# Output steps between the last turns, a first norm tile by tile, and a weight rounded inside the first slots

### Which function is being tuned?

```python
h = layernorm(x) * ln1_s + ln1_b
q, k, v = split(h @ w_qkv + b_qkv)                       # self_q, self_k, self_v
x = x + attention(q, k, v, ltor_mask) @ w_ao + b_ao      # 16 heads of 32; self_out
h = layernorm(x) * ln2_s + ln2_b
q = h @ w_q + b_q                                        # cross_q
k, v = split(ctx @ w_kv + b_kv)                          # cross_k, cross_v
x = x + attention(q, k, v, cross_mask) @ w_co + b_co     # cross_out
h = layernorm(x) * ln3_s + ln3_b
x = x + gelu(h @ w1 + b1) @ w2 + b2                      # w1_0.., w2_0..
q, k, v = x @ Wq.T, ctx @ Wk.T, ctx @ Wv.T               # last_q, last_k, last_v
out = x + alpha * softmax(q @ k.T / sqrt(512)) @ v @ Wo.T
```

### What does the change do?

The first norm takes its statistics, root, reciprocal and scaling tile by tile, and TensorE turns each tile as it is there, with spare transposes of the identity ahead, between and behind (`keep_up`). self_k is rounded by ScalarE between its steps instead of by VectorE. cross_v is rounded in the first two slots instead of ahead of the away tiles. In the drain, 9 of the 12 steps of cross_out's second tile stand between the last turns, the last rows are turned amid last_v's fourth tile, and ScalarE, VectorE and GpSimd get their work in a matching order.

```diff
--- before.py
+++ after.py
@@ -63,7 +63,7 @@
          ("cross_v", 0, 6), ("self_out", 0, 7), ("cross_v", 1, 6), ("rows", 0, 6), ("cross_v", 2, 7),
          ("cross_q", 0, 6), ("turned_q", 0, 6), ("cross_v", 3, 7), ("self_out", 1, 6),
          ("last_k", 0, 7), ("rows", 1, 7), ("last_k", 1, 6), ("cross_q", 1, 7), ("turned_q", 1, 7), ("last_k", 2, 6),
-         ("last_k", 3, 7), ("cross_out", 0, 6), ("last_v", 0, 7), ("last_v", 1, 6), ("rows", 2, 7), ("cross_out", 1, 0),
+         ("last_k", 3, 7), ("cross_out", 0, 6), ("last_v", 0, 7), ("rows", 2, 7), ("cross_out", 1, 0), ("last_v", 1, 6),
          ("last_v", 2, 1), ("last_v", 3, 2), ("rows", 3, 3)]
 ORDER += [("hidden", m, 6 + m % 2) for m in range(M)]
 ORDER += [("last_q", g, 6 + g % 2) for g in range(G)] + [("last_ctx", c, 6 + c % 2) for c in range(C)]
@@ -373,13 +373,13 @@
             both("last_v", 3)
             power_of(2)
             cut_contexts(12)
-            add_bias(2, 0)
             both("w1_0", 0)
             both("w1_0", 1)
             cut_contexts(13)
+            add_bias(2, 0)
+            cut_contexts(14)
             both("w1_0", 2)
             both("w1_0", 3)
-            cut_contexts(14)
             power_of(3)
             add_bias(2, 1)
             rests("w2_0")
@@ -563,7 +563,10 @@
 
             def after_fourth(s):
 
-                if s == 2:
+                if s < 2:
+                    round_chunk("cross_v", 2 * s)
+                    round_chunk("cross_v", 2 * s + 1)
+                elif s == 2:
                     round_keys("cross_k", 2)
                 elif s == 4:
                     make_away(CROSS, 0)
@@ -581,16 +584,18 @@
 
             act.wait_ge(eps_set, 1)
             load_table(ACT.Sqrt)
-            act.wait_ge(stat, 2 * KT)
-            act.activation(std[:, 0:KT], mv[:, 0:KT, 1], ACT.Sqrt, bias=eps[:, 0:1]).then_inc(std_done, 1)
-            load_table(ACT.Exp)
+            for t in range(KT):
+                act.wait_ge(stat, 2 * (t + 1))
+                act.activation(std[:, t:t + 1], mv[:, t, 1:2], ACT.Sqrt, bias=eps[:, 0:1]).then_inc(std_done, 1)
             act.wait_ge(cols_in, 16)
             for c in range(C):
+                round_chunk("self_k", c)
                 act.wait_ge(x_turned, c + 1)
                 act.activation(full1[:, c], norm_bank(c), ACT.Identity, bias=column("ln1_b", c),
                                scale=column("ln1_s", c)).then_inc(x_full, 1)
                 act.wait_ge(x_full, c + 1)
                 act.activation(xT1[:, HI, c], full1[:, c], ACT.Copy).then_inc(x_hi, 1)
+            load_table(ACT.Exp)
             round_block("self_v")
             for g in range(G):
                 round_product("self_k", g, S, keys[SELF][:, g, HI], column("self_k", g))
@@ -598,7 +603,6 @@
             round_block("cross_k")
             for g in range(G):
                 round_product("self_q", g, R, queries[:, g, HI], column("self_q", g))
-            round_block("cross_v")
             act.wait_ge(far_set, 1)
             make_away(SELF, 0)
             make_away(SELF, 1)
@@ -628,12 +632,11 @@
             take_scales(SLOTS - 2)
             exponent(u + 1)
             take(u)
+            exponent(u + 2)
             take(u + 1)
-            exponent(u + 2)
             exponent(u + 3)
             take(u + 2)
             take(u + 3)
-            round_values(1)
             take_scales(SLOTS - 1)
 
             act.wait_ge(ctx_done, SLOTS)
@@ -641,6 +644,7 @@
             act.activation(queries[:, G - 1, HI, tokens(QT - 1)], scaled[:, (SLOTS - 1) % 2], ACT.Copy).then_inc(ctx_hi, 1)
             round_rows(2)
             load_table(ACT.Gelu_apprx_tanh)
+            round_values(1)
             round_block("w2_0")
             round_values(2)
             round_rows(3)
@@ -739,7 +743,7 @@
             def normalise(n):
 
                 dve.wait_ge(centred, n + 1)
-                dve.wait_ge(std_done, n + 2)
+                dve.wait_ge(std_done, KT + n + 1)
                 dve.scalar_tensor_tensor(xh2[:], xh2[:], rstd[:, 0:1], norm_b[:], ALU.mult, ALU.add).then_inc(normed, 1)
 
             def rest_of_rows(n):
@@ -856,30 +860,37 @@
 
             dve.memset(eps[:], EPS).then_inc(eps_set, 1)
             dve.memset(far[:], 10000.0).then_inc(far_set, 1)
-            order = [("stats", 0)]
-            for t in range(1, KT):
-                order += [("stats", t), ("moments", t - 1)]
-            order.append(("moments", KT - 1))
-            for what, t in order:
-                if what == "stats":
-                    dve.wait_ge(x_in[t], 16)
-                    dve.bn_stats(stats[:, t, :], xr[:, t] if t < QT else xh1[:, t]).then_inc(stat, 1)
-                else:
-                    dve.wait_ge(stat, order.index(("stats", t)) + 1)
-                    dve.bn_aggr(mv[:, t, :], stats[:, t, :]).then_inc(stat, 1)
-            dve.wait_ge(std_done, 1)
-            dve.reciprocal(rstd[:], std[:]).then_inc(inv_set, 1)
-            dve.wait_ge(inv_set, 1)
-            for t in range(KT):
+            def row_moments(t):
+
+                dve.wait_ge(x_in[t], 16)
+                dve.bn_stats(stats[:, t, :], xr[:, t] if t < QT else xh1[:, t]).then_inc(stat, 1)
+                dve.wait_ge(stat, 2 * t + 1)
+                dve.bn_aggr(mv[:, t, :], stats[:, t, :]).then_inc(stat, 1)
+
+            def first_normalise(t):
+
+                dve.wait_ge(std_done, t + 1)
+                dve.reciprocal(rstd[:, t:t + 1], std[:, t:t + 1]).then_inc(inv_set, 1)
+                dve.wait_ge(inv_set, t + 1)
                 dve.tensor_scalar(xh1[:, t], xr[:, t] if t < QT else xh1[:, t], mv[:, t, 0:1], rstd[:, t:t + 1],
                                   ALU.subtract, ALU.mult).then_inc(normed, 1)
-            for c in range(C):
-                round_chunk("self_k", c)
-            for c in range(C):
+
+            def cut_rows(c):
+
                 dve.wait_ge(x_hi, c + 1)
                 dve.tensor_tensor(xT1[:, LO, c], full1[:, c], xT1[:, HI, c].bitcast(F32), ALU.subtract).then_inc(x_cut, 1)
+
+            row_moments(0)
+            for t in range(1, KT):
+                row_moments(t)
+                first_normalise(t - 1)
+            first_normalise(KT - 1)
+            for c in range(C):
+                cut_rows(c)
+                if c:
+                    rest_of_chunk("self_q", c - 1)
                 round_chunk("self_q", c)
-                rest_of_chunk("self_q", c)
+            rest_of_chunk("self_q", C - 1)
             dve.wait_ge(cols_in, 16)
             for g in range(G):
                 rest_of_product("self_k", g, S, keys[SELF][:, g, LO], keys[SELF][:, g, HI], column("self_k", g))
@@ -912,13 +923,12 @@
             add_away(u)
             apply_mask(u + 2)
             add_away(u + 1)
+            apply_mask(u + 3)
             scale_contexts(SLOTS - 2)
-            apply_mask(u + 3)
             add_away(u + 2)
             add_away(u + 3)
             rest_of_values(0)
             invert(SLOTS - 1)
-            rest_of_values(1)
             scale_contexts(SLOTS - 1)
 
             dve.wait_ge(ctx_hi, SLOTS)
@@ -929,6 +939,7 @@
             moments(3)
             centre(3)
             normalise(3)
+            rest_of_values(1)
             rest_of_values(2)
             rest_of_rows(3)
             rest_of_values(3)
@@ -1015,6 +1026,10 @@
 
                 blk = BLOCKS.index(name)
                 free_bank(name, t)
+                if (name, t) == ("cross_out", 1):
+                    pe.wait_ge(added, UNITS - 3)
+                elif (name, t) == ("last_v", 2):
+                    pe.wait_ge(added, UNITS)
                 if name == "cross_q":
                     pe.wait_ge(x_cut, C + t + 1)
                 for i, (c, hl, r) in enumerate(PIECES):
@@ -1164,11 +1179,20 @@
                 mm.then_inc(ctx_made, 1)
 
             pe.wait_ge(ident_set, 1)
-            pe.wait_ge(normed, KT)
-            for c in range(C):
-                for t in range(KT):
+            def keep_up(times):
+
+                for _ in range(times):
+                    pe.transpose(ps[:, 6, 0:P], ident[:], ident[:])
+
+            pe.wait_ge(x_in[1], 16)
+            for t in range(KT):
+                keep_up(KEEP_UP if t == 0 else KEEP_UP // 2)
+                pe.wait_ge(normed, t + 1)
+                for c in range(C):
                     mm = pe.transpose(norm_bank(c)[:, t * P:(t + 1) * P], xh1[:, t, c * P:(c + 1) * P], ident[:])
-                mm.then_inc(x_turned, 1)
+                    if t == KT - 1:
+                        mm.then_inc(x_turned, 1)
+            keep_up(2 * KEEP_UP)
             for i, (c, hl, r) in enumerate(PIECES):
                 if i % len(PASSES) == 0:
 
@@ -1208,17 +1232,25 @@
             fill(3)
             turn(UNITS - 4)
             turn(UNITS - 3)
-            all_of(rest)
+            output = rows_by_features("cross_out", 1, ctx_tile)
+            all_of(islice(output, 4))
             turn(UNITS - 2)
```

(15 more changed lines are left out.)

### Where does the old version spend its time?

The page is one execution under the profiler, slowest core; times in us unless marked ns, Lnnn a source line. Parts: engine busy times, 40 slices in busy tenths (PEclk is TensorE's granted clock), DMA queues, the critical chain, the costliest instruction groups (busy, mean ns, idle before and its releaser), DMA issues.

```text
span 261.7 us, 5396 instructions; the slowest of 8 cores (258.7 to 261.7 us)
## 1 busy us (share of the span) xinstructions
PE 239.0 (91%) x2008; PEld 192.6 (74%) x2008; DVE 177.0 (68%) x393; ACT 159.0 (61%) x348; POOL 126.1 (48%) x185
## 2 busy tenths in 40 slices
PE   0099998999999999999999999989699999999995
PEld 0087885778777767766677777768698998879795
DVE  1679708768877987689977798926594957642422
ACT  2273557678768767698676787866464445661420
POOL 1099699955158233354965721874842250070000
PEclk9999999999999999999999999999999999999999
DMA  5973898092610400104604040013076444000002
GB/s 72 341 270 103 263 270 249 18 321 38 193 40 3 163 1 3 41 3 149 122 12 163 4 162 3 0 23 141 13 250 220 164 160 160 1 3 0 0 3 80
DMA packets 6074, 27.63 MB, mean 106 GB/s; under 512 B 800, under 2 KB 1056, under 8 KB 3360
## 3 DMA queue, kind: packets, MB, share of 16 engines
q1 hardware_dynamic: 6048, 27.28, 33.7%
HBM read 26.76 MB, written 0.52 MB: 104 GB/s over the span
## 4 chain that ended last, share of the span: by engine, by line
PE 60%; POOL 11%; DVE 9%; DMA 7%; issue 7%; ACT 5%; SPq 0%; DVEq 0%; ACTq 0%; POOLq 0%
PE ps L1026 10%; PE ps L1008 10%; PE ps L1232 8%; POOL w L278 8%; PE ps L1243 8%; PE ps L1138 7%; DMA staged<-in_weights 4%; PE ps L1124 4%; PE ps L1162 3%; DMA xr<-in_x 3%; PE ps L1287 2%; PE ps L1298 2%; PE ps L1269 2%; ACT tile L521 2%; DVE ps L757 1%
## 5 line engine op out<-in xcount | busy, mean ns | idle before, releaser
L278 POOL TENSOR_TENSOR w<-staged,w 128x256 fp32r<-128x256 f32 x108 | 84.2, 809 | 46.2 <-ACT w L466 32.5
L521 ACT ACTIVATE tile<-tile,least 128x512 f32<-128x512 f32 x64 | 45.9, 719 | 7.2 <-DVE least L768 6.9
L531 ACT ACTIVATE pT<-ps 128x512 f32<-128x512 f32 x64 | 36.3, 593 | 22.7 <-PE ps L1138 22.5
L757 DVE SCALAR_TENSOR_TENSOR ps<-ps,mask 128x512 f32<-128x512 f32 x64 | 42.8, 691 | 3.3 <-PE ps L1124 3.2
L768 DVE CUSTOM_DVE_ANT_0 tile<-ps,away 128x512 f32<-128x512 f32 x64 | 42.5, 682 | 1.0 <-ACT away L512 1.0
L1138 PE MATMUL ps<-ident,tile 128*128 128x128 f32 x256 | 36.5, 275 | 1.9 <-ACT tile L521 1.6
L1138 PEld LDWEIGHTS ps<-ident,tile 128*128 128x128 f32 x256 | 29.3, 140 | 11.3 <-ACT tile L521 6.5
L466 ACT ACTIVATE w<-staged 128x512 fp32r<-128x512 f32 x52 | 28.5, 619 | 6.6 <-DMA staged<-in_weights 4.0
L1008 PE MATMUL ps<-enc,w 128*128 128x512 f32 x96 | 29.2, 419 | 0.0
L1026 PE MATMUL ps<-w,enc 128*128 128x512 f32 x96 | 28.8, 415 | 0.0
L1232 PEld LDWEIGHTS ps<-xT,w 128*128 128x128 f32 x192 | 24.9, 191 | 3.7 <-issue 1.8
(11 more groups left out here) (101 smaller groups left out, 350.7 us busy)
## 6 DMA issues: line engine op xcount, KB each, us to landing
staged<-in_weights SPq DMA_DIRECT2D x20, 1024.0 KB, 6.1
staged<-in_enc SPq DMA_DIRECT2D x1, 1024.0 KB, 6.9
bias_out<-in_rows SPq DMA_DIRECT2D x3, 256.0 KB, 5.7
xr<-in_x SPq DMA_DIRECT2D x2, 256.0 KB, 5.4
xh<-in_x SPq DMA_DIRECT2D x2, 256.0 KB, 7.5
bias_v<-in_rows SPq DMA_DIRECT2D x2, 256.0 KB, 9.8
mask<-in_mask_self SPq DMA_DIRECT2D x1, 512.0 KB, 7.8
norm_s<-in_rows SPq DMA_DIRECT2D x2, 256.0 KB, 7.5
```

Of the source, the lines that this page charges most:

```text
L278: last = pool.tensor_tensor(block_part(n, LO)[:, c, first:first + PIECE], staged[:, n % STAGES, c, first:first + PIECE], block_part(n, HI) ...
L521: act.activation(tile[:, u % TILES], tile[:, u % TILES], ACT.Exp, scale=-1.0, bias=least[:, u % TILES:u % TILES + 1], accum_out=rowsum[:, ...
L531: act.activation(pT[:, u % P_HEADS], turn_bank(u).rearrange("p (k q) -> p k q", k=KT), ACT.Copy)\
L757: dve.scalar_tensor_tensor(score_bank(u), score_bank(u), -float(HD) ** -0.5, mask[:, t], ALU.mult, ALU.mult).then_inc(masked, 1)
```

### What were the times without the change?

| | |
|---|---|
| time, 3 runs | 263.69 us median (263.04 to 263.79) |
| profiled execution | 263.5 us; span of its slowest core 261.7 us (cores 258.7 to 261.7) |
| TensorE busy | 239.0 us (91%) |
| VectorE, ScalarE, GpSimd busy | 177.0 us (68%), 159.0 us (61%), 126.1 us (48%) |
| granted TensorE clock | 0.998 to 1.000 of full speed on every core |

### What was predicted before the run?

TensorE was taken to bound the kernel, busy 239.0 of 261.7 us, so only its gaps could be won: 0.4 + 1.0 + 2.3 = 3.7 us, less 0.2 us kept back, 263.7 - 3.5 = 260.2 us, range 258.9 to 261.8 us.

### Did it help?

Run time went down by 0.83%.

The changed kernel takes 261.30 us (median of 7 runs, 259.74 to 262.14) against 263.69 us (7 runs, 262.55 to 264.54): ratio 0.9917, 95% interval 0.9895 to 0.9939, or 2.4 us faster. Its profiled execution took 261.3 us.

A forecast was written before the change was run, and what follows sets the result against it.

The forecast's parts named there:

- First norm: Norm stage up to the first scores: VectorE's tail stays, cross_k's load is released and first scores come only 0.4 us earlier.
- Start of attention: First turn idles 1.03 us behind cross_v's rounding; moving that behind the exponents of slots 0 and 1 gives 1.0 us.
- Drain: Kernel's end: nine output steps fill the turns, seven last_v steps lie behind the last turn of rows; gain 2.3 us.
- the 0.2 us kept back for such stalls: Taken off the summed gain of 3.7 us for stalls that reappear.
- The way to the other side: GpSimd's cross_v cuts wait some 10 us longer, delaying self_out's weights and last_k's load; 264.7 us; slower had chance 0.03.
- The likeliest case: Whole kernel: 260.2 us predicted, from 263.7 - 3.5 us; faster by over 0.3% had chance 0.91.

### Why was the prediction right in its direction and range and wrong in its terms?

**The outcome.** The kernel went from 263.7 to 261.3 us. The forecast was 260.2 us with a range of 258.9 to 261.8 us: direction and range held, the gain came out at 2.4 us instead of 3.5 us. The main cause of the gain is waits of TensorE taken away at two places, on every core: 1.6 us in the drain (139.3 to 137.7 us from the first turn to the MLP) and 1.3 us in self_k (12.4 to 11.0 us). On one and the same second chip, putting the old drain back gave a ratio of 0.9944 to the kernel before and 139.2 to 139.3 us for the drain's stretch; putting the old first norm and the old rounding of self_k back gave 0.9938 and 12.35 to 12.40 us for self_k. Two kernels with both parts changed had 0.9862 and 0.9885 there, 137.6 to 137.8 us and 11.1 to 11.6 us. What the slowest core keeps of it depends on when its loads land. In the first pair of traces the span of the slowest core fell by 2.2 us and the median of the cores by 3.8 us.

**First norm, forecast 0.4 us: mis-sized, and its sign was wrong on the slowest core.** The forecast said that VectorE's chain of cut, cast and rest per chunk of x stays as long as it was (3.2 us each), so that the load of cross_k, which the last of these releases, is issued 0.4 us earlier; and that the first scores gain no more than this, since ScalarE waits for that load before it rounds the queries. Three steps of this failed.

The chain did not stay. The load was issued 10.4 to 10.6 us behind the first step of self_k, for 11.5 us before, on every core: 1.1 us, because VectorE's operations are shorter where GpSimd pauses (three of the four cuts of x took 0.68 to 0.87 us on the slowest core, for 1.04 to 1.23 us before). The shorter chain also no longer holds TensorE, which takes 11.0 us for the 48 steps of self_k instead of 12.4 us. The forecast saw this gain of over 1 us and let it count for nothing.

The wait was not binding. It was taken from the one slowest core and held to bind all. But self_q to the first scores took 11.31 or 11.32 us on all eight cores before the change, whether ScalarE had waited 2.81 us for the load or not at all. So all of self_k's 1.3 us came through, until the wait began to bind.

And an earlier issue did not mean an earlier landing. On average over the cores the load was issued 1.6 us earlier and rounded 0.1 us later. On the slowest core after the change (core 4) it was issued 1.8 us earlier than on the slowest core before, 0.7 us of it because self_k began earlier there, and landed 0.7 us later; TensorE idled 2.50 us and that stretch grew by 2.6 us. Of the seven others one grew by 1.1 us, one by 0.6 us and the rest by 0.2 us or less. So between the two slowest cores the first scores came 0.6 us later, where 0.4 us earlier was forecast. Without its 2.6 us core 4 would have ended at 256.9 us and core 0, with 258.3 us, would have been the slowest, so the late load cost that execution at most 1.2 us. This is an estimate from the spans. It is the best account of why the median core gained 3.8 us and the slowest 2.2 us, but no run shows it: with cross_k rounded behind the queries the time was equal to the changed kernel's (262.48 and 262.19 us), on a chip whose clock stood at 0.81 there, where no core had a wait to remove. On the second chip, at the same low clock, one core did wait 0.97 us in one kernel and another 0.23 us in a second one. The rival, that the slowest core is only the one on which x lands last, is thus not excluded at full clock.

Inside the norm stage one share is open too. The spare transposes had TensorE at 2.4 GHz when self_k began, where its first steps ran at 1.2 GHz on five of eight cores before. Before the change this cost self_k nothing, since its length was set by VectorE's cuts (12.35 to 12.42 us on all 24 cores' traces). Whether the new 11.0 us need the spare transposes was not tried.

**Start of attention, forecast 1.0 us: right for one core in eight.** The idle 1.03 us ahead of the first turn, behind cross_v's late load, did vanish on the slowest core: the first scores to the first turn took 4.94 us there before and 3.84 us on the slowest core after. The other seven took 3.8 us before and after. With cross_v put back ahead of the away tiles, on a chip with the low clock, no core had that wait. In the difference of the two slowest cores it counts as 1.1 us, because the core with the wait was the slowest; it is no gain of every execution.

**Drain, forecast 2.3 us: the mechanism was right, the size too high by 0.7 us.** The gaps of 0.27, 0.41 and 1.61 us did close. The sum left out that the new order has waits of its own, 0.37 us ahead of the last slot's turns and 0.29 us for the third norm of the last rows; the 0.2 us kept back for such stalls were too little. The first comes from the change itself, which moved VectorE's scaling of the contexts behind a mask of the last slot, while the turn needs the bank that this scaling frees. With the scaling put back in its place the stretch took 137.2 us instead of 137.6 to 137.7 us on every core. Undoing the drain gave 139.2 to 139.3 us.

**The way to the other side did not occur.** GpSimd did stand longer: its idle time ahead of the cuts of weights rose from 46.2 to 60.7 us. But no step of TensorE came late for it: undoing the drain alone brought the stretch from the first turn to the MLP back to what it was before the change, so the slots neither lost nor gained. The 264.7 us given for it had no price for GpSimd's waits: 2.1 us more, with the two other gains kept, are 264.4 us.

**The likeliest case missed by 1.1 us** because one core's trace was taken for the kernel. Between the two slowest cores the forecast 0.4 + 1.0 + 2.3 - 0.2 us came out as -0.6 + 1.1 + 1.6 us, and 0.1 us behind the drain: 2.2 us. The terms of the front end were right or wrong by core, and that the wait at the start of attention sat on the slowest core was luck.

### What carries over to other kernels?

When the metric is the slowest of many cores, read a stretch on all of them before pricing a wait: a stretch of equal length on every core (here 11.31 us) is not bound by a load, whatever waits stand beside it, and a gap on one core only may be no more than the luck of its loads. When compute ahead of a load moves forward and the load does not land earlier, the slack between them is spent first; look for weights that are rounded in program order ahead of something urgent. When steps are moved into gaps, ask of every reordered operation which bank or buffer it frees.

### What did the runs show of the hardware?

- Loads of the same program land at different times on different cores and executions. self_k, which waits for x, began between 14.0 and 17.8 us after the start in one execution of the changed kernel. Between 30 and 40 us the slowest core moved 239 GB/s at a DMA share of 0.94 and core 5 295 GB/s at 0.95:

```profile
30.00:40.00 10.00, 8.75 (x52) 7.45 (x50) 0.88 (x3) 4.43 (x10) 8.04 (x13) 1.00 0.94 239
30.00:40.00 10.00, 9.92 (x56) 7.80 (x55) 5.20 (x12) 5.39 (x11) 9.11 (x14) 1.00 0.95 295
```

  Which of the cores' common resources made the difference was not tried. The Trainium skill ("HBM Reference", Specifications (TRN2)) says that the two cores of a domain share its bandwidth; no run here shows whether that is the reason.
- Transposes of 128 x 128 took 0.21 us each in the kernel before, when TensorE had stood idle for the first 13.25 us, and 0.11 us behind the spare transposes; the first steps of self_k 0.43 and 0.23 us. These are the levels of 1.2 and 2.4 GHz. The row of the granted clock read 1.00 in both, so this level is to be read from the time of a step.
- On two of three chips the granted clock fell to 0.81 of full speed: on the third from 31.5 to 33 us on in the kernel before and from 22.5 to 24.5 us on in the changed kernel, each time after a stretch in which TensorE was busy nearly without a gap. Self_q to the first scores then took 12.2 to 12.5 us before and 12.6 to 12.8 us after, instead of 11.3 us. The Trainium skill ("TensorE: Matmul & The Clock Gate", Part 1) names a peak-current limiter that takes a die to 13/16 of the clock, 0.8125; the traces of these two chips agree with it in the level, and the first chip's traces, at 1.00 throughout that stretch on all cores, did not show it. In 0.81 the clock lies between its two levels of 1.2 and 2.4 GHz.
- On the third chip the clock fell to 0.81 a second time, in the MLP, and only on some cores. These took 47.1 to 48.2 us instead of 46.2 or 46.3 us from the MLP's first step to its last turns, in both kernels. With cross_k rounded behind the queries, cores 0 and 1 were at 0.81 from 195 to 205 us while cores 2 and 3 of the same die stayed at 1.00, so here the clock fell for a pair of cores and not for the whole die. The cores that ran low were not the same in every trace, so the ratio 0.9883 of the third chip is not the change's alone core by core.
- The releaser that a profile names can be the wrong one of several: 0.37 us "for ScalarE's tile" was a wait for VectorE's scaling, which only the run with another order showed.
